# Superposition stage: elementwise work on VectorE over both parts, the operand's low part on GpSimd

### What is the reference?

```python
R = einsum('bnd,ned->bne', attn_r, int_Wr) - einsum('bnd,ned->bne', attn_i, int_Wi)
I = einsum('bnd,ned->bne', attn_r, int_Wi) + einsum('bnd,ned->bne', attn_i, int_Wr)
phase = arctan2(Ii * Rj - Ri * Ij, Ri * Rj + Ii * Ij)      # for each pair of fields i, j
f = cos(phase) * strength[..., None]
sup_r = einsum('bijd,bjd->bd', f, R)
sup_i = einsum('bijd,bjd->bd', f, I)
norm = sqrt(sum(sup_r ** 2 + sup_i ** 2, axis=-1, keepdims=True) + 1e-08)
sup_r, sup_i = sup_r / norm, sup_i / norm
```

### What was edited?

The imaginary half of the elementwise work goes from GpSimd to VectorE, in passes over both parts (`u` and `cos` hold real and imaginary side by side). In place of ScalarE's square root and VectorE's reciprocal, ScalarE makes `Abs_reciprocal_sqrt` of four times the squared magnitude and squares it again, and VectorE makes a Newton step of two passes: (4 y² m − 3) y with y the half root, which has the inverse's opposite sign; in the product of two unit vectors the sign falls out. `part` holds a square and then the Newton step's intermediate, `g` the root, so their other users have waits of their own. GpSimd does only the 32 gathers, the low part of every operand block from the third of the first chunk on (which VectorE did in the first chunk), and the low part of its third of each of the 16 steps.

```diff
-        u = m.sb("u", [P, 2, N, W])
-        cos = m.sb("cos", [P, 6, W])
-        cos_i = m.sb("cos_i", [P, 6, W])
+        u = m.sb("u", [P, N, 2, W])
+        cos = m.sb("cos", [P, 6, 2, W])
...
         def _(pool):
-            def low_a(c, n): ...
-            def magnitude(c, par, q): ...
-            def quarter(c, par, q, of, meanwhile): ...
...
             nc.gpsimd.memset(eps[:], 1e-8).then_inc(eps_set, 1)
             pool.wait_ge(index_landed, 16)
             for c in range(CH):
...
                     nc.gpsimd.indirect_dma_start(out=strengths[:, c, f, :], ...
+            for s in range(2, CH * N + 1):
+                pool.wait_ge(a_hi_done, s + 1)
+                nc.gpsimd.tensor_tensor(a_lo[:, s % 2], a_raw[:, s % 2], a_hi[:, s % 2].bitcast(F32),
+                                        ALU.subtract).then_inc(a_lo_done, 1)
...
-            units(pool, unit, magnitude, quarter, top_step)
-            for k in range(*STEPS_AT[N + 1]):
+            for k in range(KT):
                 top_step(k)
...
         ScalarE, magnitude:
                 nc.scalar.activation(mag[:, q % 2], ri[:, par, :, 0, cols], ACT.Square)
-                nc.scalar.activation(u[:, 1], ri[:, par, :, 1, cols], ACT.Square).then_inc(sq_done, 1)
+                nc.scalar.activation(square, ri[:, par, :, 1, cols], ACT.Square).then_inc(sq_done, 1)
                 act.wait_ge(m2_done, s + 1)
-                nc.scalar.activation(mag[:, q % 2], mag[:, q % 2], ACT.Sqrt).then_inc(mag_done, 1)
+                if later:
+                    act.wait_ge(r_step, s * 3 - 2)
+                nc.scalar.activation(g[:], mag[:, q % 2], ACT.Abs_reciprocal_sqrt, scale=4.0).then_inc(root_done, 1)
+                act.wait_ge(root_done, s + 1)
+                nc.scalar.activation(square, g[:], ACT.Square, scale=2.0).then_inc(mag_done, 1)
         ScalarE, begin_g:
                 act.wait_ge(r_step, s * 3 + 1)
-                act.wait_ge(i_step, s * 3 + 1)
+                act.wait_ge(inv_done, min(s + 2, CH * N) if type(c) is int else s + 2)
...
         ScalarE, quarter: at q == 0 the two sums of squares of the norm (sum_of) now stand before
         magnitude, the rest of the norm (norm_of) after it, as before
...
         VectorE:
-            def magnitude(c, par, q):
-                dve.wait_ge(mag_done, c * N + (q + 1))
-                nc.vector.reciprocal(mag[:, q % 2], mag[:, q % 2]).then_inc(inv_done, 1)
+            def square_of(c, q):
+                dve.wait_ge(sq_done, c * N + (q + 1))
+                nc.vector.tensor_tensor(mag[:, q % 2], mag[:, q % 2], part[:].rearrange("p (n j) -> p n j", n=N),
+                                        ALU.add).then_inc(m2_done, 1)
+            def begin_inverse(c, q):
+                dve.wait_ge(mag_done, c * N + (q + 1))
+                nc.vector.tensor_tensor(square, square, mag[:, q % 2], ALU.mult).then_inc(inv_begun, 1)
+            def inverse(c, q):
+                dve.wait_ge(inv_begun, c * N + (q + 1))
+                nc.vector.scalar_tensor_tensor(out=mag[:, q % 2], in0=square, scalar=-3.0, in1=g[:],
+                                               op0=ALU.add, op1=ALU.mult).then_inc(inv_done, 1)
...
             def quarter(c, par, q, of, meanwhile):
-                nc.vector.tensor_tensor(u[:, 0], cr, mag[:, q % 2], ALU.mult).then_inc(unit_r, 1)
-                products(nc.vector, cos, u[:, 0]).then_inc(cos_r_done, 1)
+                nc.vector.tensor_tensor(u[:], z, mag[:, q % 2].unsqueeze(2).to_broadcast([P, N, 2, W]), ALU.mult).then_inc(unit_done, 1)
+                dve.wait_ge(unit_done, s + (1 + UNIT))
+                nc.vector.tensor_tensor(cos[:, 0:3], u[:, 0:3], u[:, 1:4], ALU.mult)
+                nc.vector.tensor_tensor(cos[:, 3:5], u[:, 0:2], u[:, 2:4], ALU.mult)
+                nc.vector.tensor_tensor(cos[:, 5:6], u[:, 0:1], u[:, 3:4], ALU.mult).then_inc(prod_done, 1)
                 if of is not None:
-                    magnitude(of, None, (q + 1) % N)
+                    square_of(of, nq)
+                nc.vector.tensor_tensor(cos[:, :, 0, :], cos[:, :, 0, :], cos[:, :, 1, :], ALU.add).then_inc(cos_sum, 1)
+                if of is not None:
+                    begin_inverse(of, nq)
+                nc.vector.tensor_scalar(cos[:, :, 0, :], cos[:, :, 0, :], 1.0, None, ALU.min).then_inc(cos_done, 1)
+                if of is not None:
+                    inverse(of, nq)
                 meanwhile()
...
                 (the eight steps of g stay as they are)
...
-                nc.vector.tensor_tensor(cr, cr, g[:], ALU.mult).then_inc(r_step, 1)
+                nc.vector.tensor_tensor(z, z, g[:].unsqueeze(2).to_broadcast([P, N, 2, W]), ALU.mult).then_inc(r_step, 1)
-                nc.vector.tensor_tensor(cr[:, 0:2], cr[:, 0:2], cr[:, 2:4], ALU.add).then_inc(r_step, 1)
+                nc.vector.tensor_tensor(z[:, 0:2], z[:, 0:2], z[:, 2:4], ALU.add).then_inc(r_step, 1)
-                nc.vector.tensor_tensor(sup[:, 0, W * q:W * q + W], cr[:, 0, :], cr[:, 1, :], ALU.add).then_inc(r_step, 1)
+                nc.vector.tensor_tensor(sup[:, :, W * q:W * q + W], z[:, 0], z[:, 1], ALU.add).then_inc(r_step, 1)
```

More of the change, by code:

```diff
@@ L1260, in superposition @@
         sq_done, m2_done, mag_done, inv_done = m.sem("sq_done"), m.sem("m2_done"), m.sem("mag_done"), m.sem("inv_done")
-        unit_r, unit_i, cos_r_done, cos_i_done = m.sem("unit_r"), m.sem("unit_i"), m.sem("cos_r_done"), m.sem("cos_i_done")
+        root_done, inv_begun, unit_done, prod_done = m.sem("root_done"), m.sem("inv_begun"), m.sem("unit_done"), m.sem("prod_done")
         cos_sum, cos_done, strength_done = m.sem("cos_sum"), m.sem("cos_done"), m.sem("strength_done")
-        g_begun, g_step, r_step, i_step = m.sem("g_begun"), m.sem("g_step"), m.sem("r_step"), m.sem("i_step")
+        g_begun, g_step, r_step = m.sem("g_begun"), m.sem("g_step"), m.sem("r_step")
         eps_set, norm_sum, norm_root, norm_done, sup_done = (m.sem(x) for x in (
@@ L1270, in superposition @@
         block = ctx.enter_context(nc.Block())
-        MM, OUT, STEP, UNIT, SUM, ST = 3, 2, 3, 2, 2, 16
+        MM, OUT, STEP, UNIT, ST = 3, 2, 3, 2, 16
         PAIRS = [(0, 1), (1, 2), (2, 3), (0, 2), (1, 3), (0, 3)]
@@ L1280, in pair @@
         def pair(i, j):
[L1281 to L1287, removed]
+            return cos[:, PAIRS.index((min(i, j), max(i, j))), 0, :]
         def units(eng, unit, magnitude, quarter, top_step):
@@ L1451, in magnitude @@
                     act.wait_ge(i_out, c * 4 + (4 + OUT))
[L1452 to L1455, removed]
+                act.wait_ge(unit_done, s + (UNIT - 1))
+                act.wait_ge(r_out, (min(s + N, CH * N) if type(c) is int else s + N) + OUT)
+                later = type(c) is not int or s
+                if later:
+                    act.wait_ge(inv_done, s)
+                square = part[:].rearrange("p (n j) -> p n j", n=N)
                 nc.scalar.activation(mag[:, q % 2], ri[:, par, :, 0, cols], ACT.Square)
-                nc.scalar.activation(u[:, 1], ri[:, par, :, 1, cols], ACT.Square).then_inc(sq_done, 1)
+                nc.scalar.activation(square, ri[:, par, :, 1, cols], ACT.Square).then_inc(sq_done, 1)
                 act.wait_ge(m2_done, s + 1)
-                nc.scalar.activation(mag[:, q % 2], mag[:, q % 2], ACT.Sqrt).then_inc(mag_done, 1)
+                if later:
+                    act.wait_ge(r_step, s * 3 - 2)
+                nc.scalar.activation(g[:], mag[:, q % 2], ACT.Abs_reciprocal_sqrt, scale=4.0).then_inc(root_done, 1)
+                act.wait_ge(root_done, s + 1)
+                nc.scalar.activation(square, g[:], ACT.Square, scale=2.0).then_inc(mag_done, 1)
             def begin_g(c, q):
@@ L1470, in begin_g @@
                     act.wait_ge(strength_done, c + 1)
-                act.wait_ge(cos_done, s * 2 + 1)
+                act.wait_ge(cos_done, s + 1)
                 for j in range(N):
@@ L1475, in begin_g, with sum_of @@
                                          scale=strength[:, i, j:j + 1]).then_inc(g_begun, 1)
-            def norm_of(c, outs):
+            def sum_of(c, outs):
                 act.wait_ge(r_step, c * 12 + (12 + STEP))
-                act.wait_ge(i_step, c * 12 + (12 + STEP))
                 act.wait_ge(r_out, outs + OUT)
+                act.wait_ge(inv_done, min(c * N + 5, CH * N) if type(c) is int else c * N + 5)
                 for w in range(2):
@@ L1487, in norm_of @@
                 act.wait_ge(norm_sum, c * 3 + 2)
+            def norm_of(c):
                 nc.scalar.activation(norm[:, 1:2], norm[:, 1:2], ACT.Identity, bias=eps[:, 0:1]).then_inc(norm_sum, 1)
@@ L1497, in quarter @@
             def quarter(c, par, q, of, meanwhile):
+                ends = q == 0 and (type(c) is not int or c)
+                if ends:
+                    sum_of(c - 1, CH * N if type(c) is int and c == CH - 1 else c * 4 + 5)
                 if of is not None:
@@ L1500, in quarter @@
                 meanwhile()
```

(49 more changed lines are left out.)

### Where does the old version spend its time?

One profiled execution on the slowest core, in us unless ns is written; L12 is line 12 of the kernel. 1 busy time (PEld: TensorE's weight loads), 2 busy tenths in 40 slices (PEclk: granted clock), 3 DMA queues, 4 the chain that ended last, 5 costly groups with the idle time before them and its releaser, 6 DMA issues. The chain is left out here.

```text
span 3093.0 us, 36858 instructions
## 1 busy us (share of the span) xinstructions
PE 2735.9 (88%) x13688; PEld 2222.0 (72%) x13688; DVE 1811.4 (59%) x2235; ACT 1096.2 (35%) x1567; POOL 611.4 (20%) x533
## 2 busy tenths in 40 slices
PE   7999899999998999799999974888978777777788
PEld 6888688888886788688888863666756656555666
DVE  5477866653687667431222214655548999898254
ACT  3434453234334642231211112433443433344344
POOL 1120113021201021000000000000046666666100
PEclk9999899999999999899999987989989989888899
DMA  7974479887945597453333349999651111123331
GB/s 280 214 222 154 118 185 247 288 238 172 243 170 123 152 244 238 139 214 137 136 137 157 140 149 218 241 229 224 161 171 35 48 41 41 34 98 106 140 109 41
DMA packets 207206, 497.40 MB, mean 161 GB/s; under 512 B 20530, under 2 KB 88114, under 8 KB 193012
## 3 DMA queue, kind: packets, MB, share of 16 engines
q1 hardware_dynamic: 179040, 376.05, 38.4%
q0 software_dynamic: 20848, 71.65, 12.5%
q10 hardware_dynamic: 7204, 48.24, 3.8%
HBM read 372.15 MB, written 98.57 MB: 152 GB/s over the span
## 5 line engine op out<-in xcount | busy, mean ns | idle before, releaser
L51 PE MATMUL enc_acc<-enc_b_hi,enc_w_hi 128*128 128x512 f32 x1792 | 703.8, 393 | 47.6 <-DVE enc_w_lo L574 23.7
L53 PE MATMUL enc_acc<-enc_b_hi,enc_w_lo 128*128 128x512 f32 x1792 | 701.3, 391 | 0.0
L52 PE MATMUL enc_acc<-enc_b_lo,enc_w_hi 128*128 128x512 f32 x1792 | 701.3, 391 | 0.0
L574 DVE TENSOR_TENSOR enc_w_lo<-enc_w_raw,enc_w_hi 128x1024 fp32r<-128x1024 f32 x224 | 299.2, 1336 | 376.1 <-ACT enc_w_hi L454 376.1
L454 ACT ACTIVATE enc_w_hi<-enc_w_raw 128x1024 fp32r<-128x1024 f32 x224 | 236.7, 1058 | 596.0 <-PE enc_acc L53 494.2
L51 PEld LDWEIGHTS enc_acc<-enc_b_hi,enc_w_hi 128*128 128x128 f32 x1792 | 338.9, 189 | 122.8 <-issue 38.8
L52 PEld LDWEIGHTS enc_acc<-enc_b_lo,enc_w_hi 128*128 128x128 f32 x1792 | 339.0, 189 | 71.4 <-issue 1.0
L53 PEld LDWEIGHTS enc_acc<-enc_b_hi,enc_w_lo 128*128 128x128 f32 x1792 | 338.8, 189 | 70.4
L51 PE MATMUL sup_bank<-sup_w_hi,sup_a_hi 128*128 128x512 f32 x512 | 218.0, 426 | 116.2 <-POOL sup_a_lo L1374 95.1
L424 POOL DMA_DIRECT2D enc_w_raw<-in_w_enc x88 | 76.3, 868 | 814.7 <-DMA enc_w_raw<-in_w_enc 811.7
L51 PE MATMUL proj_acc<-proj_s_hi,proj_w_hi 128*128 128x512 f32 x512 | 200.4, 391 | 19.4 <-DVE proj_s_lo L831 19.4
(11 more groups left out here) (189 smaller groups left out, 4874.2 us busy)
## 6 DMA issues: line engine op xcount, KB each, us to landing
enc_w_raw<-in_w_enc SPq DMA_DIRECT2D x296, 512.0 KB, 4.7
enc_w_raw<-in_w_enc POOLq DMA_DIRECT2D x88, 512.0 KB, 7.5
qkv<-proj_stage_d SPq DMA_DIRECT2D x32, 1024.0 KB, 3.9
attn_kk<-qkv SPq DMA_DIRECT2D x64, 512.0 KB, 18.0
enc_block<-enc_block POOLq DMA_DIRECT2D x48, 512.0 KB, 12.9
qkv<-proj_stage_a ACTq DMA_DIRECT2D x24, 1024.0 KB, 3.9
proj_s_raw<-s SPq DMA_DIRECT2D x18, 1024.0 KB, 7.6
sup_a_raw<-attn SPq DMA_DIRECT2D x68, 256.0 KB, 3.2
```

The source lines that it names most:

```text
L51: nc.tensor.matmul(out, ah, bh, start=first, stop=False)
L52: nc.tensor.matmul(out, ah, bl, start=False, stop=False)
L53: return nc.tensor.matmul(out, al, bh, start=False, stop=last)
L574: nc.vector.tensor_tensor(w_lo[:, n % WS], in_slot(raw_index(g, p, i)), w_hi[:, n % WS].bitcast(F32), ALU.subtract).then_inc(w_lo_done, 1)
```

### What were the times without the change?

| what | before |
|---|---|
| time, median of 3 runs | 3092.93 us (3091.98 to 3097.76) |
| the profiled execution: time, span | 3094.87 us, 3093.0 us |
| busy: TensorE, VectorE, ScalarE, GpSimd | 2735.9, 1811.4, 1096.2, 611.4 us |
| 2400 to 2700 us (chunks of the superposition), busy of each 100 us: TensorE | 76.74, 76.51, 77.96 us |
| same stretch: VectorE | 93.96, 90.61, 91.67 us |
| same stretch: GpSimd | 65.85, 65.03, 65.86 us |
| same stretch: granted clock of TensorE | 0.90, 0.91, 0.88 |
| idle of TensorE before its matmuls that GpSimd's `a_lo` ended, 2150 to 2960 us | 95.1 us |

### What was expected?

The prediction took VectorE, not TensorE, to bound the kernel where the change acts. Quarters at +13 us and a start-up about 22 us late summed to +35 us, giving 3128 us, range 3085 to 3165.

### Faster or slower?

Run time went up by 0.7%.

The changed kernel takes 3114.74 us (median of 4, 3112.02 to 3121.22) against 3093.11 us before (3091.98 to 3097.76): a ratio of 1.007, 95% interval 1.0052 to 1.0089. It is 0.7% slower, about 21.6 us. The profiled execution has a span of 3110.2 us in place of 3093.0.

What follows compares the result with a forecast made beforehand.

Steps and rivals of the forecast that it cites:

- TensorE's third block would start about 22 us late: Start-up: GpSimd makes block 3's low part after 32 gathers, the last ending at 2311.74 us, plus 2.34 us.
- a chain bound by VectorE: Behind TensorE's third block: VectorE bounds the work there, so the 22 us late start is never won back.
- stall VectorE by its length: Each quarter: GpSimd's low part, 2.34 us, formerly under the reciprocal, falls among two-input passes and holds VectorE up that long.
- a quarter would take 15.9 us: Time between two successive products L1613: about 15.9 us, 0.5 longer than before; over 27 units, +13 us.
- The waits for ScalarE: Each quarter: two new VectorE waits, for root and square, then inverse before g, adding about 1 us.
- priced at 12.6 us: VectorE's passes in a quarter, from 0.69 us per 512 elements and 1.23 per 1024, with eight short steps of 2.6.
- the sum: Whole kernel: quarters +13 us and a start-up about 22 us late, together +35 us.
- The way to end faster that I named: GpSimd's pass fits VectorE's waits for ScalarE: quarter 13.6 us, 48 us returned against 22 lost, 3067 us; chance of faster 0.14.

### Why was the prediction right, and where its sizes were off?

The forecast was 3128 us, slower, and the kernel took 3114.74 us. The main cause of the outcome is the late start. The low parts of the third to the fifth operand block moved from VectorE, where they were ready some 1.3 us after the high part, to GpSimd, behind 32 gathers that it issues one after the other, one every 1.25 us, until 2309.41 us. TensorE's third block began at 2311.85 instead of 2289.04 us. With that move alone put into the kernel before, it took 3121.67 against 3096.28 us; with that move alone taken out of the changed kernel, it took 3088.95 us, 0.2% below the same 3096.28. In both traces the difference is 24.3 us of start-up.

Point by point:

- That TensorE's third block would start about 22 us late, and that a chain bound by VectorE would not win this back: right. The block started 22.8 us later in the trace, the part moved alone cost 24.3 us, and 32 quarters later none of it had come back. That the size fits so well is in part luck. It was reckoned from the end of a later block's low part, 2291.41 us, while the third block waited for the one that ended at 2288.99; and it took the last gather's end from the kernel before, 2311.74 us, where the changed kernel had it at 2309.41. The two errors, 2.4 and 2.3 us, cancel. In the changed kernel the start-up grew by 21.8 us, since its first quarter gets to its product sooner (in the kernel with the move taken out, 78.55 against 81.07 us before).
- That VectorE and GpSimd don't work at once on passes with two inputs, so that GpSimd's low part, which formerly ran beside the reciprocal, would now stall VectorE by its length: right, and shown. With the low part on GpSimd, a 512-element sum took 2.71 us in a quarter's trace, and 0.69 us once VectorE did all the low parts itself; the kernel then took 3038.87 us, 50 us less than with only the first chunk's on VectorE. I had put 2.34 us for the stall; it is 2.02.
- That a quarter would take 15.9 us, 0.5 more than before, and 27 of them 13 us: this is the term that was mis-sized, and its sign was wrong. A plain quarter took 15.11 us against 15.40. The waits for ScalarE were 0.58 and 0.61 us, about the 1 us foreseen. The passes were priced at 12.6 us by adding up durations. In the trace the durations add up to 12.4, and each independent pass begins some 0.08 us before the recorded end of the one ahead (L1573 begins at 2578.16, while the 0.96 us pass before it, begun at 2577.29, runs to 2578.25), so that 15.11 − 1.19 − 2.02 leaves 11.9 us. The forecast was thus right by the start-up, not by the quarters.
- What the sum didn't hold at all was the norm. Square root and reciprocal root take turns, ScalarE loads a table of 1.28 us twice a chunk, and both loads lie on VectorE's path: with the norm's inverse taken from the reciprocal root, and so no load and no reciprocal on VectorE, the quarters took 20.6 us less. Each of the five chunks in the middle (from the 5th to the 25th product with g) took 66.1 us against 65.0. The quarter that closes the norm grew from 16.7 to 18.0 us and the one behind it from 15.4 to 16.5; the next shrank from 15.5 to 15.1, and the one ahead of the closing quarter from 17.5 to 16.4 on average. In that one the kernel before had, in three of the five chunks, VectorE wait about 0.8 us for GpSimd's products; that this wait went with GpSimd's half is likely the gain, but no run isolates it. In the other two chunks VectorE stands still there for some 2.4 us before and 2.9 us after, and the trace names no engine that it waits for.
- Nor did the sum hold the last five quarters beside the 16 steps of the tower's first layer. From the 25th to the 32nd product with g passed 115.8 us in place of 122.4. That GpSimd's smaller share there is the reason is likely, but no run isolates it.

So the quarters came out at −2.7 us in place of +13 us, the start-up at +21.8 in place of +22, and the kernel at +21.6 in place of +35 us. The terms add up to the 17.2 us between the two profiled executions (with the 2 us less that lie outside them); the 21.6 us are between the medians, and the changed kernel's profiled execution was its fastest. The way to end faster that I named, GpSimd's pass slipping into the gaps where VectorE waits for ScalarE, didn't happen: the pass is released by ScalarE's high part, which comes while VectorE works through the products with g, 9 us ahead of the one gap and 11 ahead of the other.

### What carries over to other kernels?

An engine's queue is in order: before a short piece of work is moved to an idle engine, look at what stands ahead of it at the one moment when everyone waits for it, the start, and not at its mean busy share; here 7 us of work behind 40 us of gathers cost 24 us, in a chain that had no slack to give it back. A pass given to GpSimd beside a VectorE full of two-input passes is not free: it costs VectorE nearly GpSimd's time, here 2 us, for work that VectorE does in 1.13. And a function taken from another table set is priced by the number of switches, not by its own time.

### What did the runs show of the hardware?

- GpSimd and VectorE took turns by whole instructions. Issued 0.52 us into a VectorE pass of 1.23 us, GpSimd's pass of 2.34 us was recorded with 2.90, and VectorE's next pass of 0.69 us with 2.71. The reciprocal of before, with one input, neither held nor was held, as VectorE's and GpSimd's timeline of the kernel before shows: both have their usual length, one within the other.

```profile
2523.80 3.34 DVE L1580 RECIPROCAL sup_mag<-sup_mag 128x512 f32<-128x512 f32 x1
...
2524.85 2.33 POOL L1374 TENSOR_TENSOR sup_a_lo<-sup_a_raw,sup_a_hi 128x1024 fp32r<-128x1024 f32 x1
```

  The Trainium skill says on the page "SBUF — State Buffer", section "SBUF: two separate sides", that GpSimd and a VectorE instruction with two SBUF inputs lock each other out of a pair of ports that they share, and that whichever starts first holds it for the whole instruction; the trace agrees with the blocked pass, with the whole length, and with the one-input reciprocal left alone.
- I had not expected that filling VectorE's wait with its own low part would also shorten the steps behind it, from 2.56 to 2.19 us; no run isolates why.
- A gather of 4 numbers to each partition occupied GpSimd for 0.94 us mostly, with 0.30 us to the next: 32 of them took from 2268.70 to 2309.41 us.
- A switch of ScalarE's table cost 1.28 us, and the wait behind it grew by the same 1.28 us.
